# Deeper rings, one semaphore a place, and hits built further ahead in the two edge gathers of a graph and LSTM kernel

**Profile.** How to read it: one execution, slowest core, us unless ns; L and a number is a source line. 1 busy time by engine, 2 the same in 40 slices (tenths; PEclk the granted TensorE clock), 3 DMA queues, 4 the chain that set the end, 5 groups by cost and what they waited for, 6 DMA issues and landing times. The chain is left out here.

```text
span 4443.8 us, 59668 instructions
## 1 busy us (share of the span) xinstructions
PE 3422.0 (77%) x18753; PEld 2613.4 (59%) x18753; DVE 1898.4 (43%) x5881; ACT 912.0 (21%) x2407; POOL 1686.3 (38%) x1769
## 2 busy tenths in 40 slices
PE   7999999455567666667999554566667779999996
PEld 3444444354556555565666444445555557999996
DVE  4555300133334444454555421223334445544687
ACT  2333333000000111112333200000000002444554
POOL 1000000566666666653222366666666660000000
PEclk9999999677777777778999766777888889999998
DMA  4333444333444545553333323333444444433333
GB/s 148 149 149 149 154 168 164 116 107 110 124 122 144 161 134 148 150 150 108 116 113 110 109 86 94 107 116 122 126 138 146 152 154 147 153 126 119 110 109 113
DMA packets 246926, 580.34 MB, mean 131 GB/s; under 512 B 45059, under 2 KB 130588, under 8 KB 232783
## 3 DMA queue, kind: packets, MB, share of 16 engines
q1 hardware_dynamic: 158816, 334.44, 21.9%
q0 software_dynamic: 85344, 238.92, 18.3%
q10 hardware_dynamic: 2448, 3.15, 0.2%
HBM read 384.29 MB, written 191.42 MB: 130 GB/s over the span
## 5 line engine op out<-in xcount | busy, mean ns | idle before, releaser
L1676 POOL DMA_INDIRECT b_msg<-scratch_gx,k_src_row x782 | 770.6, 985 | 385.2 <-issue 220.0
L941 POOL DMA_INDIRECT a_msg<-scratch_hrel,k_rel_row x782 | 755.1, 966 | 424.1 <-issue 214.8
L717 PE MATMUL r_psm<-k_w,r_xnT 128*128 128x512 f32 x1568 | 696.4, 599 | 10.4 <-ACT k_slab L681 9.5
L1019 PE MATMUL a_ps<-a_hit,a_msg 128*128 128x128 f32 x3128 | 556.5, 343 | 170.6 <-issue 112.9
L1727 PE MATMUL b_ps<-b_hit,b_msg 128*128 128x128 f32 x3128 | 481.2, 317 | 197.3 <-issue 117.9
L1019 PEld LDWEIGHTS a_ps<-a_hit,a_msg 128*128 128x128 f32 x3128 | 501.3, 248 | 209.6 <-issue 137.4
L1727 PEld LDWEIGHTS b_ps<-b_hit,b_msg 128*128 128x128 f32 x3128 | 462.8, 230 | 246.4 <-issue 148.4
L2130 PE MATMUL l_psg<-k_hall,k_whhT 128*128 128x125 f32 x4640 | 550.7, 277 | 5.2 <-DVE k_hall L2256 5.2
L2130 PEld LDWEIGHTS l_psg<-k_hall,k_whhT 128*128 128x128 f32 x4640 | 538.4, 193 | 5.7 <-DVE k_hall L2256 5.7
L717 PEld LDWEIGHTS r_psm<-k_w,r_xnT 128*128 128x128 f32 x1568 | 294.2, 192 | 356.0 <-issue 342.5
L1831 DVE TENSOR_TENSOR k_accT<-k_accT,b_ps 128x256 f32 x196 | 82.6, 422 | 654.2 <-remote 476.0
(11 more groups left out here) (290 smaller groups left out, 4200.4 us busy)
## 6 DMA issues: line engine op xcount, KB each, us to landing
l_xr<-scratch_xrow SPq DMA_DIRECT2D x146, 512.0 KB
scratch_hrel<-k_slab SPq DMA_DIRECT2D x50, 1024.0 KB
scratch_hrel<-r_hst SPq DMA_DIRECT2D x48, 1024.0 KB
scratch_xrow<-n_xs SPq DMA_DIRECT2D x50, 512.0 KB
a_typ<-scratch_typ SPq DMA_DIRECT2D x196, 96.0 KB
a_msg<-scratch_hrel,k_rel_row POOLq DMA_INDIRECT x782
b_msg<-scratch_gx,k_src_row POOLq DMA_INDIRECT x782
n_xb<-scratch_gx SPq DMA_DIRECT2D x48, 256.0 KB
```

What stands on the lines that cost most here:

```text
L717: mm = pe.matmul(psm[:, c % 4], xnT[:, u, kk], k.w[:, kk, c * 512:(c + 1) * 512], start=(kk == 0), stop=(kk == 1))
L941: pool.indirect_dma_start(msg[:, q, j], None, table, bass.IndirectOffsetOnAxis(ap=rows_of[:, g, j:j + 1].bitcast(U32), axis=0)).then_inc(s ...
L1019: mm = pe.matmul(ps[:, u, kk, 0:WIN], msg[:, g % SL, j, kk * P:(kk + 1) * P], hit[:, u, j], start=(j == 0), stop=(j == pieces(g)[-1]))
L1676: pool.indirect_dma_start(msg[:, q, j], None, rows_of, bass.IndirectOffsetOnAxis(ap=k.src_row[:, g, j:j + 1].bitcast(U32), axis=0)).then_i ...
```

**Old kernel.**

| what | value |
|---|---|
| device time, median of 3 (lowest to highest) | 4071.44 us (4070.2 to 4076.07) |
| span of the profiled execution | 4443.8 us |
| TensorE busy, mean granted clock | 77%, 0.855 of full |
| VectorE, ScalarE, GpSimd busy | 43%, 21%, 38% |
| DMA, mean rate | 131 GB/s |

**Computes.**

```python
x = x + L0_gnn(layernorm(x))   # relation convolution over 100,000 edges, 16 relations
x = x + L0_ffn(layernorm(x))   # mixture of 8 experts, top 1
x = x + L1_gnn(layernorm(x))   # graph convolution over the same edges
x = x + L1_ffn(layernorm(x))   # LSTM of 256 units over 6250 steps, weighted prefix sums

# L0_gnn, with deg counted for each (relation, node):
msg = h_all[edge_type, src] / deg[edge_type, dst][:, None]
agg = segment_sum(msg, dst);  out = agg + x @ W0_w.T + W0_b
# L1_gnn, with loops added and norm = dinv[src] * dinv[dst]:
out = leaky_relu(segment_sum(norm[:, None] * (x @ W)[src], dst) + b, 0.2)
```

**Patch.** The ring of the first gather has 8 places and that of the second 12 (four of them in the memory of `slab`, which is free by then); each place has one semaphore for its four pieces instead of four semaphores. Hits have 4 buffers in the first gather and 6 in the second, the one-hots 4. In slot g VectorE makes the one-hot of group g+4 and the hits of group g+2 (second gather: g+4) and adds group g-1; TensorE makes the degree product of group g+3 and the sums of group g. Tiles start two slots later, and their steps lie further apart in slots. The sums run over pieces in the outer loop and over the two halves in the inner one. `LONGEST = 1` makes every run of groups one group long, so `run_of[g]` is g and every group begins and closes its own sum.

```diff
-    SL, XR, SR, XN = 7, 4, 16, 16
+    SL, XR, SR, XN = 8, 4, 16, 16
+    HB, HT = 4, 4
...
-    s_m = [[k.pool_dma_sem(f"a_m{u}{j}") for j in range(PER)] for u in range(SL)]
+    s_m = [k.pool_dma_sem(f"a_m{u}") for u in range(SL)]
...
-        hit = sb("a_hit", [P, 2, PER, WIN])
+        hit = sb("a_hit", [P, HB, PER, WIN])
...
-        hotT = sb("a_hotT", [3 * k.R, 2, EG], BF16)
+        hotT = sb("a_hotT", [3 * k.R, HT, EG], BF16)
...
-            begin = [k.ready[t] if along else t for t in range(NT)]
+            begin = [k.ready[t] + 2 if along else t for t in range(NT)]
...
-            slots = range(begin[-1] + 11)
+            slots = range(begin[-1] + 15)
...
                     def sums(g):
-                        u = g % 2
+                        n = k.run_of[g]
+                        begins, closes = g in k.leads, g + 1 in k.leads or g + 1 == NG
                         pe.wait_ge(s_p, g + 1)
-                        if g >= 2:
-                            pe.wait_ge(s_add, g - 1)
+                        if begins and n >= 2:
+                            pe.wait_ge(s_add, n - 1)
+                        pe.wait_ge(s_m[g % SL], landed(g))
                         for j in pieces(g):
-                            pe.wait_ge(s_m[g % SL][j], 16 * (g // SL + 1))
...
                     for g in slots:
-                        if along and g + 1 < NG:
-                            weigh(g + 1)
+                        if along and g + 3 < NG:
+                            weigh(g + 3)
                         if along and g < NG:
                             sums(g)
...
                     def build(g):
                         u = g % 2
                         v.wait_ge(s_wt, g + 1)
-                        if g >= 2:
-                            v.wait_ge(s_mm, g - 1)
+                        if g >= HB:
+                            v.wait_ge(s_mm, g - HB + 1)
...
                     for g in slots:
+                        if along and g + 4 < NG:
+                            hot(g + 4)
                         if along and g + 2 < NG:
-                            hot(g + 2)
-                        if along and g + 1 < NG:
-                            build(g + 1)
+                            build(g + 2)
...
-                        if along and g < NG:
-                            add(g)
+                        if along and (g in k.leads[1:] or g == NG):
+                            add(g - 1)
...
-    SL, XR, XB = 7, 4, 6
+    SL, XR, XB = 12, 4, 6
+    HB = 6
...
-            first = [k.ready[t] if along else t for t in range(NT)]
+            first = [k.ready[t] + 2 if along else t for t in range(NT)]
...
-            slots = range(first[-1] + 6)
+            slots = range(first[-1] + 10)
...
                     for g in slots:
-                        if along and g + 1 < NG:
-                            build(g + 1)
+                        if along and g + 4 < NG:
+                            build(g + 4)
...
-                        if along and g < NG:
-                            add(g)
+                        if along and (g in k.leads[1:] or g == NG):
+                            add(g - 1)
```

More of the change, by code:

```diff
@@ L23 @@
 CUTS = 5
+LONGEST = 1
 class K:
@@ L225, in _ @@
                     if a == 0:
-                        pe.wait_ge(s_dv, 2)
+                        pe.wait_ge(s_dv, 2 + sum(1 for _, _, m in k.regions if m > 1))
                         pe.wait_ge(s_wc, 2)
@@ L260, in _ @@
                 link(v.tensor_scalar(base_f[:], base_f[:], float(k.NP - WIN), None, ALU.min))
+                for a, z, m in k.regions:
+                    if m > 1:
+                        run = base_f[:, a:z].rearrange("o (n m) -> o n m", m=m)
+                        link(v.tensor_copy(run[:, :, 1:m], run[:, :, 0:1].broadcast_to([1, (z - a) // m, m - 1])))
                 out(0)
@@ L823, in _ @@
                                 bass.IndirectOffsetOnAxis(ap=rows_of[:, g, j:j + 1].bitcast(U32), axis=0)
[L824 to L827, removed]
+                            ).then_inc(s_m[q], 16)
+                    for q in range(SCAN):
+                        pool.wait_ge(s_m[q], 16 * PER * 2 * NB)
                 @block.sync
@@ L896, in sums @@
                         rest(k, pe, s_add, g + 1)
-                        for j in range(PER):
-                            rest(k, pe, s_m[q % SL][j], 16 * (2 * i + q // SL + 1))
+                        rest(k, pe, s_m[q % SCAN], 16 * PER * (2 * i + q // SCAN + 1))
                         for kk in range(2):
                             for j in range(PER):
-                                mm = pe.matmul(ps[:, u, kk, 0:WIN], msg[:, q % SL, j, kk * P:(kk + 1) * P],
+                                mm = pe.matmul(ps[:, u, kk, 0:WIN], msg[:, q % SCAN, j, kk * P:(kk + 1) * P],
                                                hit[:, u, j], start=(j == 0), stop=(j == PER - 1))
@@ L943, in _ @@
                                     bass.IndirectOffsetOnAxis(ap=rows_of[:, g, j:j + 1].bitcast(U32), axis=0)
[L944 to L947, removed]
+                                ).then_inc(s_m[q], 16)
+                    for g in range(NG - SL, NG if along else 0):
+                        pool.wait_ge(s_m[g % SL], landed(g))
                 @block.sync
@@ L963, in _ @@
                     if along:
-                        types(0)
-                        types(1)
+                        for g in range(5):
+                            types(g)
                     sp.dma_start(gw[:], gate_w.rearrange("(k p) e -> p k e", p=P)).then_inc(S["ld"], 16)
@@ L971, in _ @@
                     for g in slots:
-                        if along and g + 2 < NG:
-                            types(g + 2)
+                        if along and g + 5 < NG:
+                            types(g + 5)
                         if g == slots[len(slots) // 2]:
                             slab_weights(k, sp, w1, w2)
-                        for t in begun(g - 2):
+                        for t in begun(g - 3):
                             if t + XR < NT:
                                 load(t + XR)
-                        for t in begun(g - 3):
+                        for t in begun(g - 4):
                             sp.wait_ge(S["a"], t + 1)
@@ L984, in _ @@
                             sp.dma_start(k.gx[t * P:(t + 1) * P, 0:D], gd[:, t % XR]).then_inc(s_d[t % XR], 16)
-                        for b in ended(g - 10):
+                        for b in ended(g - 12):
                             sp.wait_ge(S["sl"], b + 1)
@@ L1005, in weigh @@
                         for j in range(PER):
-                            mm = pe.matmul(psw[:, u, j * P:(j + 1) * P], hotT[:, u, j * P:(j + 1) * P],
-                                           k.thirds[:, bass.ds(at, WIN)], start=True, stop=True)
+                            mm = pe.matmul(psw[:, u, j * P:(j + 1) * P], hotT[:, g % HT, j * P:(j + 1) * P],
+                                           k.thirds[:, bass.ds(at[0], WIN)], start=True, stop=True)
                         mm.then_inc(s_wt, 1)
                     def sums(g):
-                        u = g % 2
+                        n = k.run_of[g]
+                        begins, closes = g in k.leads, g + 1 in k.leads or g + 1 == NG
                         pe.wait_ge(s_p, g + 1)
-                        if g >= 2:
-                            pe.wait_ge(s_add, g - 1)
+                        if begins and n >= 2:
+                            pe.wait_ge(s_add, n - 1)
+                        pe.wait_ge(s_m[g % SL], landed(g))
                         for j in pieces(g):
-                            pe.wait_ge(s_m[g % SL][j], 16 * (g // SL + 1))
[L1017 to L1020, removed]
+                            for kk in range(2):
+                                mm = pe.matmul(ps[:, n % 2, kk, 0:WIN], msg[:, g % SL, j, kk * P:(kk + 1) * P],
+                                               hit[:, g % HB, j], start=(begins and j == 0 and kk == 0),
+                                               stop=(closes and j == pieces(g)[-1]), skip_group_check=True)
                         mm.then_inc(s_mm, 1)
@@ L1024, in turn_sums @@
                         if along:
-                            pe.wait_ge(s_add, k.ready[t])
+                            pe.wait_ge(s_add, len([a for a in k.leads if a < k.ready[t]]))
                         if t >= 1:
@@ L1073, in _ @@
                     if along:
-                        weigh(0)
+                        for g in range(3):
+                            weigh(g)
                     for g in slots:
-                        if along and g + 1 < NG:
-                            weigh(g + 1)
+                        if along and g + 3 < NG:
+                            weigh(g + 3)
                         if along and g < NG:
                             sums(g)
-                        for t in begun(g - 4):
[L1081 to L1086, removed]
```

(109 more changed lines are left out.)

86 lines of the change are left out of this document (46 added, 40 removed).

**Predicted.** It took full-ring stops from the TensorE-VectorE chain, on top of GpSimd's pace, to bound the gathers: 182 + 138 = 320 us, of which 110 + 110 = 220 gained, left at 215, giving 3855 us, between 3740 and 3990.

**After the run.** The edit cost 0.66% of the run time.

The kernel after takes 4102.16 us (median of 4, 4093.49 to 4103.2), the kernel before 4073.76 us (4070.2 to 4076.1) in the same comparison: a ratio of 1.0066, 95% interval [1.0052, 1.0080]. The change costs some 28 us.

What follows compares the result with a forecast made beforehand.

Steps and rivals of the forecast that it cites:

- GpSimd's own pace: Both gathers: 0.97 us plus 0.31 us idle, 1.28 us a piece, about 5.1 us a group.
- stops at a full ring: Both gathers: GpSimd waits beyond its ordinary gaps, some 182 us in the first, about 138 us net in the second.
- the chain between TensorE and VectorE: Both gathers: the two engines wait for each other, with two hits buffers built one group ahead, so the ring fills.
- I leave it at 215: Whole kernel: gain of 220 us of the trace, set at 215 because timed executions are shorter than the profiled one.
- waits for TensorE's sums: First gather: 87 GpSimd waits at the full ring, taking 123.2 + 86.2 us.
- More hits ahead, deeper rings: Both gathers: hits and degree products two or more groups early, second ring of 12; 110 us gained in each.
- The other side: Drains of both gather stages: tiles starting two slots later lengthen them, nothing gained between; about 4090 us, slower given 0.06.

**Why the prediction was wrong.**

The forecast was 3855 us, and the kernel took 4102 us, against 4074 before.

- **What bounds the gathers.** The prediction read GpSimd's own pace rightly as 1.28 us a DMA, then put 182 us in the first gather and 138 us in the second on top, as stops at a full ring, and took the chain between TensorE and VectorE as their cause. This step failed. In a second profile of the same kernel, which spans 4066.2 us like the timed runs, GpSimd stops 13 and 15 times, for 4.0 and 4.6 us in all, 0.31 us each like its ordinary gap, and the gathers take 992 and 996 us, 782 times 1.27. Leaving out 94 of 782 DMAs in each gather of the old kernel saved 222 us, which shows the pace of GpSimd as the bound; TensorE and VectorE followed at 4.5 us a group, so their chain has time to spare. The change leaves the number of DMAs and their pace alone.
- **The profile it rested on.** The profiled execution spanned 4443.8 us, the timed ones 4071. The prediction scaled that away ("I leave it at 215") instead of asking which stage held the 372 us. It also took 123 us of the first gather's stops, which the profile puts to `remote`, for waits for TensorE's sums. The trace could have told: the gathers took 1176 and 1147 us of the 4443.8, all else 2121. If all else took as long in the timed runs, their 4071 us leave 1950 for both gathers, and twice 782 DMAs at 1.27 us are already 1986. So the timed kernel had no room for ring stops at all, and something outside the gathers was shorter too: in the second profile the drains, from the last gather DMA to the next stage, are, by 41 us (35.0 and 28.4 us instead of 58.3 and 46.4).
- **More hits ahead, deeper rings.** Deeper buffers were forecast to bring 220 us. The kernel after with nearly the old tile schedule (tiles one slot later, steps as before) took 4080.9 us, still 10 above the kernel before: the new rings, semaphores, hits and one slot of delay bring nothing together. TensorE waits for the gather's data (242 us in the first gather before, 256 after), and work prepared earlier only waits longer for them.
- **The other side.** The prediction named tiles that start later and lengthen both drains as the strongest way to a slower kernel, at 4090 us, and gave it 0.06. This is what happened. **The main cause of the 28 us is the tile schedule:** put alone into the old kernel it took 4100.8 us, as much as the whole change. The drains grew from 35.0 to 46.4 us and from 28.4 to 44.3 us, 27.3 of the 33.5 us between the profiled spans of 4066.2 and 4099.7 us.
- **Why the drain grows.** While the gather runs, a tile's delay is hidden behind GpSimd's pace. What is moved past the last group is not. In the first drain (read in the profiles of before and after) one more batch of routing stands on VectorE for 7.6 us, and TensorE idles 6.0 us until its result; in the 14.6 us that follow, the granted clock is 0.50 (the 1.2 GHz level), and four multiplies of a tile take 1.91 us where they took 1.03 before that idle time. In the second, 14 instead of 9 halves of the LSTM's input were left to move out. The schedule as a whole is shown as the cause by the runs; these steps are read from the traces, and what each is worth was not tried. Nor is it settled how the cost divides between the later begin and the wider steps: the kernel after stood 10 us above before with one slot of delay and the old steps, 22 with two slots, and 28 with the wider steps too, with intervals that overlap.

The first profile's second gather, the wait behind its first and the start of its LSTM stage, on which the 1147 us and the drains of 58.3 and 46.4 us rest:

```profile
L1676 POOL DMA_INDIRECT b_msg<-scratch_gx,k_src_row x782: 949/953/1454, 2525.9 to 3672.7; - x196
```

```profile
  POOL x_none L1526: 58.3, 1
```

```profile
L2176 ACT ACTIVATE l_warm<-k_zero x1: 203/203/203, 3719.1 to 3719.1; 128x1 f32<-128x1 f32 x1
```

**What to carry to other kernels.**

Before a wait in a profile is priced, add up the stages and see that the profiled span and the timed median can be the same kernel; where they differ by more than the whole expected gain, take the floor of each stage (issues times their spacing) and see what the timed median leaves for waits. Buffers and work ahead help only where a consumer holds up the producer, so look who waits for whom in an undisturbed trace. In a stage bound by its producer, a delay of the work that follows is hidden while the producer runs and paid in the drain: pipelines there should be as short as the data allow.

**What the runs showed of the hardware.**

The same kernel showed two profiled executions that differ by 9% (4443.8 and 4066.2 us), almost all of it in the gathers (335 us) and the drains behind them (41 us). The instructions of GpSimd and VectorE there were not slower in the long one: the gather's DMA had a median of 953 ns in both, VectorE's add 422 ns; TensorE's multiplies of the first gather took 343 ns on average against 333. What differed is the waits: VectorE's adds of the first gather waited 350.9 us in the long execution for something the profile calls remote, and none under that name in the short one (the long one first):

```profile
L1159 DVE TENSOR_TENSOR k_accT<-k_accT,a_ps 128x256 f32 x196 | 82.4, 420 | 507.9 <-remote 350.9 <-PE a_ps L1019 81.9 <-issue 66.4
```

```profile
L1159 DVE TENSOR_TENSOR k_accT<-k_accT,a_ps 128x256 f32 x196 | 82.6, 421 | 419.5 <-PE a_ps L1019 379.2 <-issue 29.9 <-DVE g_pick L1216 4.5
```

TensorE's mean granted clock was 0.855 in the long one and 0.906 in the short one. Whether the lower clock or the late signals came first, and what disturbed that execution, was not tried and stays open.

The Trainium skill (Perfetto Trace Analysis, section on the DMA Instruction — SWDGE (GPSIMD)) says that the reported end of a DMA issued by GpSimd is when its last descriptor is generated, not when its data have been moved. The trace agrees: the gather's row reports 0.953 us, and its data land 2.7 us at the least and 3.0 us at the median after the issue (first gather of the short execution). Neither figure is the 1.27 us from start to start that sets the time here.
